# Two-layer attention on eight cores: second-layer scores and maxima as pairs of 64-row tiles

**Profile.** How to read it: one execution, slowest core, us unless ns; L and a number is a source line. 1 busy time by engine, 2 the same in 40 slices (tenths; PEclk the granted TensorE clock), 3 DMA queues, 4 the chain that set the end, 5 groups by cost and what they waited for, 6 DMA issues and landing times.

```text
span 196.6 us, 3475 instructions; the slowest of 8 cores (195.3 to 196.6 us)
## 1 busy us (share of the span) xinstructions
PE 182.7 (93%) x1105; PEld 109.3 (56%) x1105; DVE 114.6 (58%) x255; ACT 106.7 (54%) x197; POOL 42.2 (21%) x94
## 2 busy tenths in 40 slices
PE   7899999999979999888999999998999989899994
PEld 3366656665436585554654444533535666556994
DVE  6335768667663974687667776830322658445760
ACT  3054327786885594513686776687781128541520
POOL 7001111333351200010010010059360570004000
PEclk9999999999999999999999999999999999999999
DMA  5554820000000034644402850600000000000001
GB/s 122 136 180 124 260 81 3 3 7 6 10 10 3 0 103 98 125 149 97 75 0 81 210 196 12 206 0 5 0 0 3 0 0 0 3 0 2 3 0 53
DMA packets 7912, 11.64 MB, mean 59 GB/s; under 512 B 504, under 2 KB 5048, under 8 KB 7896
## 3 DMA queue, kind: packets, MB, share of 16 engines
q1 hardware_dynamic: 7896, 11.43, 21.6%
HBM read 9.36 MB, written 1.84 MB: 57 GB/s over the span
## 4 chain that ended last, share of the span: by engine, by line
PE 68%; DVE 10%; ACT 4%; issue 2%; DMA 1%; SPq 0%; DVEq 0%; ACTq 0%
PE PV L718 12%; PE PS L679 8%; PE PS L642 7%; PE PS L518 7%; PE PS L523 6%; PE PS L729 4%; PE PS L602 4%; PE PS L654 3%; PE PS L583 3%; PE PS L683 3%; PE PS L590 3%; DVE na L922 3%; PE PS L625 2%; PE PS L528 2%; PE PS L662 2%
## 5 line engine op out<-in xcount | busy, mean ns | idle before, releaser
L843 ACT ACTIVATE prob<-PS 128x512 f32<-128x512 f32 x64 | 36.6, 598 | 13.7 <-PE PS L679 11.5
L922 DVE TENSOR_REDUCE na<-PS 128x1 f32<-128x1024 f32 x24 | 29.2, 1224 | 12.0 <-PE PS L642 11.9
L718 PE MATMUL PV<-prob,Vst 128*32 128x256 f32 (+2 forms) x352 | 31.1, 429 | 1.3 <-DVE prob L896 0.9
L679 PE MATMUL PS<-Qh,QK 128*128 128x512 f32 x64 | 26.4, 442 | 0.7 <-DMA Qh<-mrow 0.7
L1064 POOL CAST mp<-na 128x8 fp32r<-128x8 f32 (+1 forms) x24 | 4.8, 200 | 93.2 <-issue 43.9
L642 PE MATMUL PS<-QK,Qh 128*128 128x512 f32 x64 | 22.4, 431 | 1.9 <-ACT QK L786 0.7
L602 PE MATMUL PS<-parts,sel 128*128 128x512 f32 (+2 forms) x80 | 19.8, 375 | 0.7 <-DVE parts L871 0.7
L767 ACT ACTIVATE parts<-PS,first 128x512 fp32r<-128x512 f32 (+2 forms) x12 | 7.1, 591 | 21.9 <-PE PS L518 21.9
L841 ACT ACTIVATE prob<-PS 77x512 f32<-77x512 f32 x32 | 17.5, 588 | 2.3 <-PE PS L683 1.5
L871 DVE SCALAR_TENSOR_TENSOR parts<-PS,first,parts 128x512 fp32r<-128x512 f32 (+2 forms) x12 | 7.6, 630 | 19.1 <-ACT parts L767 19.0
L729 PE MATMUL PS<-quiet 128*128 128x512 bf16 x57 | 16.3, 421 | 1.2 <-DVE quiet L954 1.2
(11 more groups left out here) (101 smaller groups left out, 279.8 us busy)
## 6 DMA issues: line engine op xcount, KB each, us to landing
k_rows<-parts SPq DMA_DIRECT2D x6, 256.0 KB
QK<-k_rows SPq DMA_DIRECT2D x4, 384.0 KB, 5.9
late<-in_late SPq DMA_DIRECT2D x5, 256.0 KB, 4.6
xT<-in_xT SPq DMA_DIRECT2D x2, 512.0 KB, 5.5
X<-in_x SPq DMA_DIRECT2D x2, 512.0 KB, 7.3
xT<-in_w SPq DMA_DIRECT2D x2, 512.0 KB, 8.0
normedT<-in_w SPq DMA_DIRECT2D x1, 1024.0 KB, 7.0
w_sa<-in_saw SPq DMA_DIRECT2D x1, 768.0 KB, 10.6
```

The costliest lines, as they stand in the source:

```text
L679: return mm(ps.rearrange("p (s t) -> p s t", s=2), QK[kt // TPB][:, pair, kt % TPB * P:(kt % TPB + 1) * P], Qh1[:, :, pair, :], start=True ...
L718: ins = mm(out, weight, moving, start=(kt == 0), stop=(k != 1 or kt == KT - 1))
L843: ins = act_fn(prob1[:, u % 2, 2 * n:2 * n + 2, :].rearrange("p h t -> p (h t)"), ps, ACT.Exp, scale=SCALE)
L922: return vec.tensor_reduce(dst[:, h % 2, h // 2, i:i + 1], ps, AX.X, ALU.max, negate=True)
```

**Timings so far.**

- Time before, median of 3: 198.94 us (198.05 to 198.97)
- Profiled execution: 198.45 us, span 196.6 us
- Span of the cores: 195.3 to 196.6 us
- Mean granted TensorE clock: 0.998 to 1.000
- TensorE busy: 182.7 us, 93% of the span
- VectorE busy: 114.6 us, 58%
- ScalarE busy: 106.7 us, 54%
- Score matmuls of the second layer (line 679): 64 of 128x512
- Maxima matmuls of the second layer (line 642): 64 of 128x512

**Reference program.**

```python
x = attn0(x, ctx) + x                          # cross-attention to 77 context tokens
qn = layernorm(x, ln1); q, k, v = split(qn @ sa_in_w.T + sa_in_b)
s = einsum("bhqd,bhkd->bhqk", q, k) * HD ** -0.5   # second layer: 1024 queries x 1024 keys, 16 heads
sa = softmax(s) @ v
x = x + merge_heads(sa) @ sa_out_w.T + sa_out_b
x = x + cross_attn(layernorm(x, ln2), ctx)
x = x + gelu(layernorm(x, ln3) @ w1.T + b1) @ w2.T + b2
```

**Patch.** A pair of heads is no longer multiplied as one product over 128 rows with a masked copy of Q for each head. It is two products over 64 rows each, one head each, from one unmasked Qh1, written to two different banks. A step's scores are four such matmuls of 256 columns; bank s holds head s of both pairs. A unit of the maxima is now one query tile and one pair against 512 keys (two matmuls of 512 columns, one bank each) and one reduction of two results; partial maxima of the two halves of the keys are joined by a minimum of the negated values for every group. Scores of a step are issued together and the maxima after them; the values are issued two steps at a time, with four buffers of exponentials in place of two. Maxima run 6 steps ahead in place of 4, so two more of them stand before the first scores.

```diff
-LEAD1 = 4
+LEAD1 = 6
+PROBS1 = 4
...
+    plan += [("rq1", 0), ("q1", 1), ("rk1", 0, 0), ("rk1", 0, 1), ("rstd", 0, TPB, NT)] + halves(0, (0,))
...
+    plan += halves(0, (1,)) + [("t1", 1, 0), ("t1", 1, 1), ("v1", 1), ("rk1", 0, 3), ("v1", 2), ("k1", 1, 0)]
...
-    plan += [("v1", 4), maxes[0], ("v1", 5), ("rows1", 0), ("load", "k1", 1, 1), ("v1", 6), maxes[1]]
-    plan += [("fill", 2, maxes[2]), maxes[2], ("fill", 2, maxes[3]), maxes[3]]
-    more = {0: [("v1", 7)], 1: [("rq1", 2)], 2: [("rq1", 3)], **{5 + n: [("fetch", "late", n)] for n in range(5)},
+    plan += [("v1", 4), maxes[0], ("v1", 5), ("rows1", 0), ("load", "k1", 1, 1), ("v1", 6), maxes[1], ("v1", 7)]
+    for m in range(2, LEAD1):
+        plan += [("fill", 1, maxes[m]), maxes[m]]
+    more = {0: [("rq1", 2)], 2: [("rq1", 3)], **{5 + n: [("fetch", "late", n)] for n in range(5)},
             11: [("fetch", "w1", 0)], 12: [("fetch", "w1", 1)], 13: [("fetch", "w2")], 21: [("split1", 0)], 22: [("split1", 1)],
             25: [("v2",)], 26: [("k2", 0)], 27: [("k2", 1)], 28: [("mask", 0), ("split2", 0)], 29: [("mask", 1), ("split2", 1)]}
-    for t in range(UNITS1 + 1):
+    for t in range(UNITS1):
         g, kt = divmod(t, KT)
-        if t < UNITS1:
-            plan += [("s1", t, 0)] + maxes[LEAD1 + t:LEAD1 + t + 1] + [("s1", t, 1)]
-        if t:
-            plan += [("pv1", t - 1)]
-        if kt == KT - LEAD1 + 1 and g + 1 < NQUAD:
-            plan += [("rows1", g + 1)]
-        if kt == 1 and g:
-            plan += [("out1", g - 1)]
+        plan += [("s1", t, s) for s in range(2)]
+        for m in maxes[LEAD1 + t:LEAD1 + t + 1]:
+            plan += [m] + ([("least1", m[1])] if m[2] == MAXES1 - 1 else [])
+        plan += [("pv1", t - n) for n in (3, 2)] if kt % 2 and t > 1 else []
+        plan += [("rows1", g + 1)] if kt == KT - LEAD1 + 1 and g + 1 < NQUAD else []
+        plan += [("out1", g - 1)] if kt == 2 and g else []
         plan += more.get(t, [])
+    plan += [("pv1", UNITS1 - 2), ("pv1", UNITS1 - 1)]
...
-        Qh1 = sb("Qh1", [P, 2, PAIRS, OWN], F32R)
+        Qh1 = sb("Qh1", [P, PAIRS, OWN], F32R)
...
-        prob1 = sb("prob1", [P, 2, QUAD, OWN])
-        hid = prob1[:, :, :, :].rearrange("p a h t -> p (a h) t")
+        prob1 = sb("prob1", [P, PROBS1, QUAD, OWN])
...
-                    BANKS[w] = [RING + len(EARLY) % SBANKS]
+                    BANKS[w] = [RING + (early_bank + n) % SBANKS for n in range(2 if kind == "half1" else 1)]
+                    early_bank += len(BANKS[w])
...
+        def step_of(w):
+
+            if w[0] == "half1":
+                return 0, w[1], w[2] // OT, w[2] % OT
+            return w[1], w[2] % NB, w[2] // NB // OT, w[2] // NB % OT
...
-                    g, (h, i) = w[1] if kind == "max1" else 0, divmod(w[2], OT)
-                    pair = 2 * g + h // 2
-                    blocks = range(NB) if kind == "max1" else (w[1],)
+                    g, tb, n, i = step_of(w)
+                    pair = 2 * g + n
                     if kind == "half1":
                         pe.wait_ge(exp_done, UNITS0 * QUAD)
                     pe.wait_ge(*READ["rq1", pair // 2])
-                    for n, tb in enumerate(blocks):
-                        if g < NQUAD // KC:
-                            pe.wait_ge(*READ["rk1", tb, pair])
-                        else:
-                            pe.wait_ge(loaded[f"k1_{tb}_1"], 16 * 2)
-                            pe.wait_ge(loaded[f"ones_{tb}"], 16 * 2)
-                        ins = mm(ps[:, n * BLK:(n + 1) * BLK], Qh1[:, h % 2, pair, i * P:(i + 1) * P], QK[tb][:, pair, :],
-                                 start=True, stop=True)
+                    if g < NQUAD // KC:
+                        pe.wait_ge(*READ["rk1", tb, pair])
+                    else:
+                        pe.wait_ge(loaded[f"k1_{tb}_1"], 16 * 2)
+                        pe.wait_ge(loaded[f"ones_{tb}"], 16 * 2)
+
+                    for s in range(2):
+                        r = slice(s * HALF, (s + 1) * HALF)
+                        ins = mm(PS[:, BANKS[w][s], :], Qh1[r, pair, i * P:(i + 1) * P], QK[tb][r, pair, :], start=True, stop=True)
...
-                if k == 1:
-                    g, kt = divmod(u, KT)
-                    pe.wait_ge(*rows_sent(("rows1", g)))
-                    pair = 2 * g + n
-                    return mm(ps.rearrange("p (s t) -> p s t", s=2), QK[kt // TPB][:, pair, kt % TPB * P:(kt % TPB + 1) * P],
-                              Qh1[:, :, pair, :], start=True, stop=True)
...
+            def scores1(t):
+
+                b, (g, kt) = BANK_NO["s1", t, 0], divmod(t, KT)
+                pe.wait_ge(exp_done, b + 2 - SBANKS)
+                if t == 0:
+                    pe.wait_ge(*READ[[x for x in EARLY if x[0] == "half1"][-1]])
+                pe.wait_ge(*rows_sent(("rows1", g)))
+                for n in range(2):
+                    for s in range(2):
+                        r = slice(s * HALF, (s + 1) * HALF)
+                        ins = mm(ST[:, (b + s) % SBANKS, n * OWN:(n + 1) * OWN],
+                                 QK[kt // TPB][r, 2 * g + n, kt % TPB * P:(kt % TPB + 1) * P], Qh1[r, 2 * g + n, :],
+                                 start=True, stop=True)
+                        if n == 1:
+                            ins.then_inc(st_done, 1)
...
-                        for s in range(2):
-                            ins = act_fn(Qh1[:, s, 2 * i:2 * i + 2, :].rearrange("p n t -> p (n t)"), ring(w), ACT.Copy,
-                                         scale=cols[:, C_SIDE + s:C_SIDE + s + 1])
+                        ins = act_fn(Qh1[:, 2 * i:2 * i + 2, :].rearrange("p n t -> p (n t)"), ring(w), ACT.Copy)
...
-                    if u >= 2:
-                        act.wait_ge(pv_done, PV_NO[f"pv{k}", u - 2])
+                    probs = 2 if k == 0 else PROBS1
+                    if u >= probs:
+                        act.wait_ge(pv_done, PV_NO[f"pv{k}", u - probs])
...
-                        ins = act_fn(prob1[:, u % 2, 2 * n:2 * n + 2, :].rearrange("p h t -> p (h t)"), ps, ACT.Exp, scale=SCALE)
+                        ins = act_fn(prob1[:, u % PROBS1, n:QUAD:2, :], ps.rearrange("p (h t) -> p h t", h=2), ACT.Exp, scale=SCALE)
...
+                if kind in ("max1", "half1"):
+                    g, tb, n, tile = step_of(w)
+                    if g >= 2:
+                        dve.wait_ge(least_ready, g - 1)
+                    dve.wait_ge(*SIDE[w])
+                    dst = na_half[:, g % 2, tb, :, n, tile]
+                    if kind == "max1":
+                        return vec.tensor_reduce(dst, ps.rearrange("p (s k) -> p s k", s=2), AX.X, ALU.max, negate=True)
+                    vec.tensor_reduce(dst[:, 0:1], PS[:, BANKS[w][0], :], AX.X, ALU.max, negate=True).then_inc(dve_read, 1)
+                    return vec.tensor_reduce(dst[:, 1:2], PS[:, BANKS[w][1], :], AX.X, ALU.max, negate=True)
...
-                    vec.tensor_tensor(na[1][:, 0], na_half[:, 0], na_half[:, 1], ALU.min).then_inc(least_ready, 1)
+                    g = w[1]
+                    dve.wait_ge(*READ[("half1", NB - 1, MAXES1 // NB - 1) if g == 0 else ("max1", g, MAXES1 - 1)])
+                    if g >= 2:
+                        dve.wait_ge(mp_ready, 2 * (ROW_NO["rows1", g - 2] + 1))
+                    vec.tensor_tensor(na[1][:, g % 2], na_half[:, g % 2, 0], na_half[:, g % 2, 1], ALU.min).then_inc(least_ready, 1)
```

More of the change, by code:

```diff
@@ L116, in make_plan @@
     plan += [("x1", last - 1), ("pv0", last), ("q1", 0), ("k1", 0, 0), ("out0", last), ("x1", last), ("stats", 0, TPB, NT)]
-    plan += [("rq1", 0), ("q1", 1), ("rk1", 0, 0), ("rk1", 0, 1), ("rstd", 0, TPB, NT)] + halves(0, (0, 1))
+    plan += [("rq1", 0), ("q1", 1), ("rk1", 0, 0), ("rk1", 0, 1), ("rstd", 0, TPB, NT)] + halves(0, (0,))
     plan += [("norm", 0, TPB, NT), ("ones", 1), ("k1", 0, 1), ("v1", 0), ("rq1", 1), ("rk1", 0, 2), ("store", "k1", 0, 1)]
-    plan += halves(0, (2, 3, 4)) + [("t1", 1, 0), ("t1", 1, 1), ("v1", 1), ("rk1", 0, 3), ("v1", 2), ("k1", 1, 0)]
@@ L121, in make_plan @@
-    plan += halves(0, (5, 6, 7)) + [("load", "k1", 0, 1), ("v1", 3), ("rk1", 1, 0), ("rk1", 1, 1)] + halves(1, (0, 1, 2))
-    plan += [("k1", 1, 1)] + halves(1, (3,)) + [("store", "k1", 1, 1), ("rk1", 1, 2), ("rk1", 1, 3)] + halves(1, (4, 5, 6, 7))
-    plan += [("least1",)]
+    plan += halves(0, (1,)) + [("t1", 1, 0), ("t1", 1, 1), ("v1", 1), ("rk1", 0, 3), ("v1", 2), ("k1", 1, 0)]
+    plan += halves(0, (2, 3)) + [("load", "k1", 0, 1), ("v1", 3), ("rk1", 1, 0), ("rk1", 1, 1)] + halves(1, (0, 1))
@@ L124, in make_plan @@
+    plan += [("k1", 1, 1)] + halves(1, (2, 3)) + [("least1", 0), ("store", "k1", 1, 1), ("rk1", 1, 2), ("rk1", 1, 3)]
     maxes = [("max1", m // MAXES1, m % MAXES1) for m in range(MAXES1, NQUAD * MAXES1)]
-    plan += [("v1", 4), maxes[0], ("v1", 5), ("rows1", 0), ("load", "k1", 1, 1), ("v1", 6), maxes[1]]
```

(72 more changed lines are left out.)

**After the run.** Run time went up by 2.1%.

The changed kernel takes 202.88 us (median of 4 runs, 202.11 to 203.22) against 198.69 us: a ratio of 1.0206, 95% interval 1.0188 to 1.0223. It is slower by 2%, outside the forecast range of 189 to 199.5 us.

A forecast was written before the change was run, and what follows sets the result against it. TensorE was taken to set the loop's pace, with ScalarE and VectorE slack. Minus 7.7 us for steps, plus 2.5 and 1.5, minus 1 and 1, gave minus 5.7, thus about 193.5 us, range 189 to 199.5.

The forecast's parts named there:

- Two row tiles run at once, and the products cost half: Second layer's attention loop: two 64-row tiles overlap, so a step's scores need about 0.23 us instead of 0.47, maxima likewise.
- A step takes 1.45 us in place of 1.69: Attention loop: halved products and values taken two steps at a time save 0.24 us a step, after exponentials and three banks.
- Over 32 steps 7.7 us: Attention loop: the gain of 0.24 us a step, counted for all 32 steps, saves 7.7 us.
- tile switches at side work: Side work: switching tiles was expected to take back about 1.5 us of the gain.
- the last group's wait for its rows: Last group: maxima finished two steps earlier should mostly hide its 1.72 us wait for rows, saving 1 us.
- Two more maxima ahead cost 2.5 us: Ahead of the loop: two more maxima, at the 1.23 us of a reduction, add 2.5 us.
- Shorter maxima before the loop save 1 us: Before the loop: maxima become shorter, saving about 1 us.
- The strongest way to the other side: Loop: row tiles do not overlap, a step takes about 1.75 us, time 202 us; slower by over 0.5% had chance 0.15.

**Why the prediction was wrong.**

The main cause of the slower time is outside the loop, in the first group's maxima. Each of their units now takes two of the three score banks, so the next one cannot start until the reduction of the one before is done, and that reduction stands behind a split on VectorE that waits for ScalarE. TensorE's waits for it rose from 0.6 to 4.5 us on an undisturbed core, and after them the granted clock fell to 0.50 for several microseconds on seven of eight cores. With a fourth bank for these units, and their order, pairs and reductions as changed, the kernel took 196.68 us in place of 202.88. With single-head units on one bank each, everything else as changed, it took 196.66 us. With the paired units alone in the old kernel it took 202.78 us against 198.24. Together with the kernels before and after these runs make a square. The starts and lengths are those of core 2, a core with full clock in all four; the times are medians of the slowest core, and the ratios are to the kernel before in the same session:

| first group's units | loop | loop starts at | loop lasts | time | ratio |
|---|---|---|---|---|---|
| single | old | 90.7 us | 54.0 us | 198.69 us | 1 |
| paired, 3 banks | old | 93.5 us | 54.1 us | 202.78 us | 1.0229 |
| single | new | 93.9 us | 48.2 us | 196.66 us | 0.9936 |
| paired, 3 banks | new | 97.1 us | 48.2 us | 202.88 us | 1.0206 |

Pairing moves the start of the loop by about 3 us under either loop (2.8 and 3.2) and leaves its length alone. Under the new loop it costs 6.2 us of time (5.4 by the ratios). The rest is the clock: with products of zeros in the waits the time fell by 3.3 us, to 199.57 (by 2.3 with the ratios), and on core 6, whose clock fell, pairing moves the start of the loop by 6.9 us (94.8 to 101.7) where it moves it by 3.2 on core 2.

Point by point:

- *Two row tiles run at once, and the products cost half.* Right. Two products of 512 columns for a maximum take 0.23 us in the chain in place of 0.47.
- *A step takes 1.45 us in place of 1.69, because the exponentials and three banks take part of the gain back.* Right for a step with maxima, in its path too: 1.46 us, with the exponential in the chain. *Over 32 steps 7.7 us.* Mis-sized: this took the gain for every step. The last steps have no maxima, 12 of them before and 14 after, and such a step became longer, 1.34 us in place of 1.23. An estimate from these rows, 20 steps of 1.69 and 12 of 1.23 against 18 of 1.46 and 14 of 1.34, gives a gain of 3.5 us for the steps. With plus 1.5 for tile switches at side work and minus 1 for the last group's wait for its rows, the forecast for the loop was minus 7.2; measured on core 2 it is minus 5.8. The wait for the rows, 1.78 us of DMA in the chain of core 2 before, is no longer in its chain after; what this gave is not measured by itself. Against it two reductions of 1.24 and 1.23 us stand in the first steps (100.36 and 101.71 us) and one of 1.24 us at 114.25. No run shows the 1.5 us of tile switches by itself.
- *Two more maxima ahead cost 2.5 us.* Ahead of the loop this was near: with single units the new loop starts 3.2 us later than the old. But in the whole it was mis-sized: with two maxima fewer ahead the changed kernel took 202.47 us against 202.88, and its loop lasted 49.7 us in place of 48.2.
- *Shorter maxima before the loop save 1 us.* This is the step that failed. It counted the length of the products (0.5 us each) and not the banks that a unit holds. The paired units cost 3 us by their waits, plus the clock: where the sum had minus 1 us, 5.4 to 6.2 us of loss were measured, and that is most of the 9.4 us between 193.5 and 202.88. (The terms add up to minus 5.7 us, 193.2 from 198.94, where 193.5 was stated.)
- *The clock.* No term stood for it, and it had read 0.998 or more on every core before. Waits with TensorE idle brought it down ahead of the loop, though not on every core: with products of zeros in these waits the falls there were gone from every core. The new loop has falls of its own at its start, on single cores, also without the waits.
- *The strongest way to the other side* named row tiles that do not overlap, at 202 us. That the time came near this is luck: the tiles overlap.

What the runs leave open: why the clock fell on seven cores of the changed kernel and on two when the paired units were put into the old kernel, with waits of nearly the same length (4.5 and 4.4 us); and what brings it down at the start of the new loop. TensorE is less busy in the new loop (45.6 of 56 us from 90 us on, on core 2, where it was 54.2), but no run changed that alone.

**What to carry to other kernels.**

When a unit of work is made wider, count the buffers that it holds against those there are: two of three banks leaves no overlap at all, and in a fixed order of work on each engine the wait then reaches whatever stands ahead of the reader. Read the stretches that a change touches beside its loop as carefully as the loop. Before a gain per step is multiplied by the number of steps, look whether all steps hold the work that became cheaper. Where an engine with a granted clock loses work and gains waits, put a term for the clock into the sum.

**What the runs showed of the hardware.**

Two 64-row products on the two halves of the array, into two banks, took 0.23 us for 2 x 512 columns where two full products took 0.47. The Trainium skill, "TensorEngine Tiling (Array Packing)", section "Restrictions and Gotchas", says that row tiles raise the pressure on PSUM, since different row tiles write to different banks. The runs agree in a sense: the overlap came in full, and a unit that needs two banks at once, out of three, cost more than it gave (202.88 us on three banks, 196.68 on four). The wait belongs to the unit of two banks and not to the row tiles, as the same units with products over 128 rows waited as long (4.4 us).

The granted clock differs from core to core in one execution. In the changed kernel core 2 held 1.000 while cores 0 and 6 had 0.974 and 0.975, with one program and waits of the same length (4.5 us); the loop then starts at 97.1 and at 101.3 and 101.7 us. Products of zeros into an idle bank, 17 in the three waits, kept the clock at 1.00 on every core up to 98 us. The kernel before, at 0.998 or more on every core, gave no sign of these falls.
